# Two gated transformer blocks on eight cores: x's first steps placed ahead of the weight splits, and all five engine orders laid out anew

## The chip, the cores and the metric

One Trainium2 chip, all 8 of its cores. The 16 sequences are split over the cores, two to a core, and no core waits for another. The metric is the device time of the slowest core, in microseconds; lower is better. A TensorE product runs at one of two clocks, 1.2 or 2.4 GHz, and the profile gives the granted clock as a share of the higher one.

## The reference

Two blocks follow each other on x (16 sequences of 256 tokens, 128 channels). Each takes a layer norm of x, computes an attention s and a gate g, and adds s * g to x:

```python
x = L0_attn_y
xn = _layernorm(x, axis=-1)
s = _L0_attn_ref(xn, ...)          # 16 heads of 64: q, k, v, softmax(q k^T / 8) v, output product
g = _silu(_L0_ffn_ref(xn, ...))    # relu(xn w1 + b1) w2 + b2, width 512
x = x + s * g
xn = _layernorm(x, axis=-1)
s = _L1_attn_ref(xn, ...)          # 16 heads of 8, weights binarized: alpha * sign(W)
g = _silu(_L1_ffn_ref(xn, ...))    # ternary W_fc, exact gelu, layer norm, ternary W_proj
x = x + s * g
return x
```

## The kernel before

A core has four *items*: 0 and 1 are its two sequences in the first block, 2 and 3 the same two in the second. The names of the steps carry the item first: `x3` turns item 3's normalized rows into columns, `qk0_1` makes queries and keys of head pair 1 of item 0.

The work is cut into named steps, and four hand-laid lists of names (`TENSOR_ORDER`, `SCALAR_ORDER`, `VECTOR_ORDER`, `POOL_ORDER`) say in which order each engine takes them; an engine never takes a later step first. In `TENSOR_ORDER` the digits behind the @ are the PSUM banks that the step fills. Semaphores tie the lists together: `made(...)` waits for a product, `freed(...)` until a bank has been read out, `done(...)` for a step of another engine. A bank's next user waits until its last one is read out, so the bank digits set waits too.

The first steps of an item: statistics of its rows on VectorE (`stat`, `var`), the power -1/2 on GpSimd (`rstd`), the normalized rows on VectorE (`xn`), their transposition on TensorE (`x`), and a split into a high part (`xh`, ScalarE) and a low part (`xl`, VectorE), since a float32 product is made of three products of such parts. The weights are split in the same way: `wsh`, `wvh`, `wlh` write the high parts on ScalarE, and `wsl`, `wvl`, `wll` the low parts, on VectorE or GpSimd through one helper:

```python
def split_low(eng, e, low, of, high, name):
    eng.wait_ge(*done(name))
    eng.tensor_tensor(low, of, high.bitcast(F32), ALU.subtract).then_inc(step_sems[e], 1)
```

In the first block a head pair goes through `qk` (TensorE), `qh`/`ql` (split of queries and keys, ScalarE and VectorE), `sc` (scores), `mx` (row maxima, VectorE), `ex` (exponentials, ScalarE), `pt` (transposed probabilities, TensorE) copied out by `pc`, `iv`, `wd`, `r`, `rc` (inverses of the sums, widened on GpSimd and transposed), `pv` (weighed values) and `ac` (their product with the inverses). `o` and `z` are the output and gate products, `u` and `upd` add them to x.

In the second block `q` and `k` are read out by `rw` into rows, `tp` and `st` split them by mask for stacks of four heads, `ss` makes scores, `ms` their maxima, `sh` and `sa` add the maxima to the queries, `sx` makes the scores again (keys by queries), `es` takes exponentials, `pw` weighs the values, `bc` copies, `ab` transposes, `nm` divides, `at`, `tc`, `y` are the output product, `h`, `ge`, `hs`, `hv`, `hr`, `hm`, `hn`, `ht`, `hc`, `z` the gate. The ternary weights of that gate come from `cut` (sums of absolute values on TensorE), `cutc`, `under` and `tern` (VectorE); `h` needs `tern0`.

TensorE begins with `warm` steps, products of the identity with itself whose result nobody reads. Loads are issued once at the start by SyncE and ScalarE: the first sequence's rows, then weights, with the second sequence's rows third on SyncE's queue.

Of the kernel before, what the change touches and what calls it, by code (L numbers as in the profile page):

```python
# [35 lines left out]
o0_0@0 sc1_2@12 sc1_1@63 qk1_4@4 qk1_5@5 pt20@7 pt16@0 f1_1@1 v1_0@3 r1_0@4 cut0@6 x2@3 qk1_6@2 qk1_7@5 sc1_3@07
pt21@1 pt19@4 pt18@6 v1_1@3 k2_0@1 q2_0@4 pt17@2 f1_0@6 k2_1@3 sc1_4@12 sc1_5@47 pv1_0@6 pv1_1@0 r1_1@3 q2_1@1 v1_3@6
pt24@4 sc1_7@52 sc1_6@36 r1_2@1 pt23@0 v1_2@4 pt25@7 pt30@5 r1_4@0 h2_1@1 pt22@7 h2_0@6 z1@4 pt29@7 pv1_2@1 pv1_3@6
pt28@4 pt26@3 r1_3@7 pv1_4@1 ss2_1@2504 pt31@7 r1_6@3 pv1_6@6 pt27@1 ss2_0@5743 pv1_7@2 pv1_5@0 r1_5@6 ht2_0@1 sh2_1@4
sh2_0@3 r1_7@7 gb0@5 ss2_3@6014 ht2_1@7 o1_1@3 ss2_2@2517 o1_0@6 sx2_0@0431 z2@5 sx2_1@7260 sh2_2@3 sh2_3@4 ap0@1 w2@5  # L40
# [16 lines left out]
mask0 stat0 var0 xn0 wsl1 wvl0 stat1 xl0 var1 wsl2 xn1 ql0_1 ql0_0 wsl3 ql0_2 mx0 mx3 mx2 mx1 hb0 vc0_1 ql0_3 obc0  # L57
iv0_1 iv0_0 ql0_4 mx5 mx4 ql0_5 pc2 vc0_3 xl1 iv0_2 mean0 mx6 mx7 scale0 pc3 rc0_0 pc5 pc6 ac0_0 ql0_6 pc7 mx9 mx10
ql0_7 mx8 mx11 pc9 iv0_3 iv0_4 ac0_2 pc8 ac0_1 iv0_5 mx15 mx14 mx13 mx12 rc0_3 pc11 ac0_3 iv0_7 pc14 rc0_5 iv0_6 zr0
pc13 ql1_0 gt0 mx17 mx16 ac0_5 ql1_3 ac0_4 iv1_0 ac0_6 ac0_7 ql1_2 ql1_1 u0_1 u0_0 upd0 mx20 stat2 mx19 var2 mx18  # L60
ql1_4 mx21 xn2 vc1_0 ql1_5 iv1_1 fc1_1 iv1_2 cutc0 under0 under1 xl2 mx22 mx23 ql1_6 tern1 tern0 rw2_0 fc1_0 rw2_3
mx24 mx26 mx25 ac1_0 ql1_7 mx27 iv1_3 rw2_2 ac1_1 iv1_4 tp2_2 mx30 mx31 iv1_5 mx29 rc1_2 pc25 mx28 projw0 pc22 hs2_1
hs2_0 zr1 hv2 pc29 iv1_6 ac1_2 hm2 pc30 iv1_7 gt1 rc1_3 ac1_3 ac1_4 ms37 ms39 ms36 ms38 ac1_6 ms34 ms35 ms33 ms32
ac1_5 sa2_1 rc1_7 sa2_0 ac1_7 gbc0 ms46 ms44 ms45 ms47 u1_1 ms42 ms41 ms43 ms40 u1_0 upd1 stat3 var3 zr2 sa2_2 sa2_3
xn3 wc2 gt2 apc0 xl3 wp0 bc2_0 rw3_0 rw3_1 bc2_1 hs3_0 hs3_1 rw3_3 nm2_0 hv3 rw3_2 ms51 ms49 hm3 ms50 ms48 ms53 ms55
# [1203 lines left out]
```

## Time and profile before

| what | value |
|---|---|
| median of 3 runs | 152.85 us (152.77 to 153.0) |
| the profiled execution | 153.05 us |
| span of its slowest core (6) | 151.5 us; the other cores 147.5 to 151.4 |
| TensorE busy | 131.3 us (87%), 1184 products |
| VectorE busy | 115.5 us (76%) |
| ScalarE busy | 101.0 us (67%) |
| GpSimd busy | 44.1 us (29%) |
| DMA | 5.41 MB, nearly all in the first fifth of the span |

The span runs from a core's first to its last instruction; 1.55 us of the profiled execution lie around it. A busy share is a mean over stages that are limited by different things. PE stands for TensorE, DVE for VectorE, ACT for ScalarE, POOL for GpSimd, SP for SyncE.

### The profile page before, as it was taken

To read this page: it belongs to the slowest core of one execution; us is meant where nothing else is said; L and a number is where in the kernel's file an instruction comes from. 1 tells how busy PE (TensorE), PEld (TensorE's weight loads), DVE (VectorE), ACT (ScalarE), POOL (GpSimd) and SP (SyncE) were. 2 spreads that over 40 slices of the span, in tenths; PEclk is the share of its full clock that TensorE was granted. 3 is DMA by queue.
4 is the path that set the end of the run, shared out by engine and by line. 5 is a ranking of instruction groups with operands and counts; after the bars stand their busy time and mean duration, and the time that the engine had idled before them with its cause. 6 is when DMAs were issued, how large, how long until landed. Compare 5 with 4: busy or idle time off the path is not lost.

```text
span 151.5 us, 4568 instructions; the slowest of 8 cores (147.5 to 151.5 us)
## 1 busy us (share of the span) xinstructions
PE 131.3 (87%) x1184; PEld 105.9 (70%) x1184; DVE 115.5 (76%) x285; ACT 101.0 (67%) x279; POOL 44.1 (29%) x59
## 2 busy tenths in 40 slices
...
DMA packets 2903, 5.41 MB, mean 36 GB/s; under 512 B 320, under 2 KB 1344, under 8 KB 2880
## 3 DMA queue, kind: packets, MB, share of 16 engines
...
q14 instruction: 12, 0.10, 0.2%
...
## 4 chain that ended last, share of the span: by engine, by line
PE 73%; issue 8%; DMA 6%; DVE 6%; ACT 3%; SPq 1%; POOL 0%; DVEq 0%; ACTq 0%; POOLq 0%
PE psum L479 10%; PE psum L460 10%; PE psum L449 8%; DMA x_rows<-y 6%; PE psum L525 5%; PE psum L415 5%; PE psum L515 5%; PE psum L416 4%; PE psum L417 4%; PE psum L609 3%; PE psum L467 3%; PE psum L596 2%; PE psum L576 2%; PE psum L586 2%; ACT probs_t L786 2%
## 5 line engine op out<-in xcount | busy, mean ns | idle before, releaser
L780 ACT ACTIVATE probs<-psum,neg_max 128x256 f32<-128x256 f32 x64 | 29.9, 493 | 7.6 <-DVE neg_max L1007 5.9
L1007 DVE TENSOR_REDUCE neg_max<-psum 128x2 f32<-128x512 f32 x32 | 20.8, 682 | 1.9 <-PE psum L449 1.9
L786 ACT ACTIVATE probs_t<-psum 128x512 f32<-128x512 f32 x32 | 16.7, 602 | 7.5 <-PE psum L596 5.7
L368 POOL TENSOR_TENSOR inv_wide<-row_inv,ones 128x256 f32<-128x256 f32 x16 | 9.7, 615 | 36.9 <-DVE row_inv L1026 36.9
L1019 DVE TENSOR_REDUCE max_wide<-psum 128x2 f32<-128x512 f32 x32 | 19.9, 683 | 0.5 <-PE psum L576 0.5
L460 PE MATMUL psum<-ident,probs 128*128 128x128 f32 x128 | 18.6, 277 | 0.6 <-issue 0.5
L460 PEld LDWEIGHTS psum<-ident,probs 128*128 128x128 f32 x128 | 14.2, 141 | 4.0 <-issue 2.9
L479 PE MATMUL psum<-probs_t,v_rows 128*64 128x256 f32 x128 | 15.8, 386 | 0.0
L780 ACT ACTIVATION_READ_ACCUMULATOR probs<-psum,neg_max 128x1 f32 x64 | 14.4, 225 | 0.0
L769 ACT ACTIVATE qk_high<-psum,qk_first_sb 128x256 fp32r<-128x256 f32 x16 | 7.8, 490 | 5.8 <-PE psum L449 3.6
L479 PEld LDWEIGHTS psum<-probs_t,v_rows 128*64 128x64 f32 x128 | 8.5, 136 | 4.6 <-issue 0.8
L415 PE MATMUL psum<-xt_high,qk_high_w 128*128 128x256 f32 x32 | 10.4, 325 | 1.4 <-DVE xt_low L990 1.4
L725 ACT ACTIVATE probs_t<-psum 128x512 f32<-128x512 f32 x18 | 10.6, 622 | 1.4 <-PE psum L460 0.9
L609 PE MATMUL psum<-probs_t,v_pad 128*32 128x256 f32 x128 | 8.6, 383 | 2.9 <-DVE attn_q L1135 1.3
L877 DVE COPY probs_t<-psum 128x512 f32<-128x512 f32 x14 | 9.6, 686 | 1.3 <-PE psum L460 1.2
L449 PE MATMUL psum<-qk_high 64*128 64x256 f32 x64 | 10.2, 312 | 0.0
L346 POOL TENSOR_TENSOR ln_rstd<-ln_var,minus_half 128x2 f32<-128x2 f32 x4 | 3.1, 784 | 24.3 <-DVE ln_var L887 24.3
L416 PE MATMUL psum<-xt_high,qk_low_w 128*128 128x256 f32 x32 | 9.7, 302 | 0.0
L417 PE MATMUL psum<-xt_low,qk_high_w 128*128 128x256 f32 x32 | 9.6, 299 | 0.0
L449 PE MATMUL psum<-qk_high,qk_low 64*128 64x256 f32 x64 | 9.2, 279 | 0.0
L449 PE MATMUL psum<-qk_low,qk_high 64*128 64x256 f32 x64 | 9.1, 278 | 0.0
L997 DVE SCALAR_TENSOR_TENSOR qk_low<-psum,qk_first_sb,qk_high 128x256 fp32r<-128x256 f32 x16 | 7.6, 478 | 1.5 <-ACT qk_high L770 1.5
...
## 6 DMA issues: line engine op xcount, KB each, us to landing
...
```

The lines of the kernel that those rows point to most:

```text
L415: pe.matmul(to, a_high, b_high, start=True, stop=False)
L416: pe.matmul(to, a_low, b_high, start=False, stop=False)
L417: return pe.matmul(to, a_high, b_low, start=False, stop=True)
L449: last = pe.matmul(to[k][:, t * TOKENS:(t + 1) * TOKENS], q_part[own, slot, 0, t * P:(t + 1) * P], k_part[own, slot, 1, :], start=(n == 0) ...
L460: last = pe.transpose(to[:, col:col + P], probs[:, h % RP, qt, kt * P:(kt + 1) * P], ident[:, :])
L479: last = pe.matmul(to[k * DH0:(k + 1) * DH0, 0:TOKENS], v_rows[:, i, kt, h * DH0:(h + 1) * DH0], probs_t[:, (i * HEADS + h) % RT, kt, :], ...
L609: last = pe.matmul(to[k * ROWS:(k + 1) * ROWS, 0:TOKENS], v_pad[:, seq_of(i), kt, h % HEADS, :], probs_t[:, h % RT, kt, :], start=(kt == 0 ...
L725: act.activation(to, src, ACT.Copy).then_inc(out_sem, 1)
L780: last = act.activation(probs[:, h % RP, t, :], src[:, t * TOKENS:(t + 1) * TOKENS], ACT.Exp, bias=neg_max[:, h % RM, t:t + 1], accum_out= ...
L786: act.activation(to, src, ACT.Exp).then_inc(free, 1)
L1007: dve.tensor_reduce(neg_max[:, h % RM, :], src.rearrange("p (t k) -> p t k", t=TILES), AX.X, ALU.max, negate=True).then_inc(own, 1)
L1019: dve.tensor_reduce(max_wide[:, unit1(i, u) % 2, :, at], src.rearrange("p (t k) -> p t k", t=TILES), AX.X, ALU.max, negate=True).then_inc( ...
```

## The change

All four orders are new, and the steps stand on partly different engines. No product of the computation is added or taken away; TensorE has one `warm` step fewer (14 for 15). ScalarE takes on net five read-outs from VectorE (among them `rw2_2`, `rw2_3`, `rw3_0`, `rw3_2`, `rw3_3`), and VectorE takes `tp3_0` and `tp3_1` from GpSimd and gives it `tp2_2`. Piece 0 of the query and key weights is split on VectorE and piece 2 on GpSimd, the other way round than before.

The tiles `attn_q` and `attn1_t` move into the space of `wfc_raw`, with a wait on `tern0` ahead of their first use. Two further ways of dividing by the sums are written into the code (`nr` and `no` steps on GpSimd, inverses sent through DRAM), and both lists that would use them, `ON_POOL` and `BY_DMA`, are empty.

```diff
+ON_POOL = []
+BY_DMA = []
 TENSOR_ORDER = """
-warm0@ warm1@ warm2@ warm3@ warm4@ warm5@ warm6@ warm7@ warm8@ warm9@ warm10@ warm11@ x0@0 warm12@ warm13@ warm14@
+warm0@ warm1@ warm2@ warm3@ warm4@ warm5@ warm6@ warm7@ warm8@ warm9@ warm10@ x0@0 warm11@ warm12@ qk0_0@1 qk0_1@2
...
-wsh0 wsh1 wvh0 wvh1 xh0 wsh2 wlh0 qh0_1 qh0_0 vc0_0 wsh3 qh0_2 qh0_3 ex0 ex3 ex2 ex1 qh0_4 xh1 sg1 qh0_5 pc1 ex5 ex4
+wsh0 xh0 wvh1 wsh1 wvh0 qh0_0 qh0_1 wlh0 wsh3 vc0_2 qh0_2 wsh2 qh0_3 ex3 ex0 ex1 ex2 qh0_4 sum0 xh1 pc2 sum1 qh0_5 ex4
...
-zero0 wsl0 rstd0 wvl1 rstd1 wll0 wd0_1 wd0_0 wd0_2 wd0_3 wd0_4 wd0_5 wd0_7 wd0_6 pre0 wd1_0 rstd2 wd1_1 wd1_2 tp2_1
+zero0 rstd0 wvl1 rstd1 wll0 wsl2 wd0_0 wd0_1 wd0_2 wd0_4 wd0_3 pre0 wd0_5 wd0_6 wd0_7 wd1_0 wd1_1 wd1_2 rstd2 wd1_3
...
-        attn_q = sb("attn_q", [P, TILES, D])
-        attn1_t = sb("attn1_t", [P, TOKENS])
+        attn_q = wfc_raw[:, 0:TILES * D].rearrange("p (t d) -> p t d", t=TILES)
+        attn1_t = wfc_raw[:, TILES * D:TILES * D + TOKENS]
...
                 elif kind == "nm":
                     i, half = n
+                    dve.wait_ge(*done("tern0"))
```

**The start.** On VectorE, from the first sequence's statistics on, the order was the following; `x_rows` are the loaded rows, `xn` the normalized ones, `xt_low` the low part of the transposed ones, `qk_low_w` and `wv_low` low parts of weights.

```order
L970 BN_STATS ln_stats<-x_rows 128x6 x2
L884 BN_AGGR ln_mv<-ln_stats 128x2 x2
L887 TENSOR_SCALAR ln_var<-ln_mv 128x2
L983 TENSOR_SCALAR xn<-x_rows,ln_mv,ln_rstd 128x128 x2
L315 TENSOR_TENSOR qk_low_w<-qk_rest_sb,qk_high_w 128x512
L315 TENSOR_TENSOR wv_low<-wv_raw,wv_high 128x512
L970 BN_STATS ln_stats<-x_rows 128x6 x2
L990 TENSOR_TENSOR xt_low<-psum,xt_high 128x256
```

Now it is this, on the same engine at the same place:

```order
L1024 BN_STATS ln_stats<-x_rows 128x6 x2
L938 BN_AGGR ln_mv<-ln_stats 128x2 x2
L941 TENSOR_SCALAR ln_var<-ln_mv 128x2
L347 TENSOR_TENSOR qk_low_w<-qk_first_sb,qk_high_w 128x512
L1037 TENSOR_SCALAR xn<-x_rows,ln_mv,ln_rstd 128x128 x2
L1044 TENSOR_TENSOR xt_low<-psum,xt_high 128x256
L1024 BN_STATS ln_stats<-x_rows 128x6 x2
L938 BN_AGGR ln_mv<-ln_stats 128x2 x2
L941 TENSOR_SCALAR ln_var<-ln_mv 128x2
L347 TENSOR_TENSOR qk_low_w<-qk_rest_sb,qk_high_w 128x512
L347 TENSOR_TENSOR wv_low<-wv_raw,wv_high 128x512
```

`xt_low` has moved ahead of the second sequence's statistics and of two weight splits, and the split of the first weight piece has come ahead of `xn`. On GpSimd, behind the memsets of the start, the order was:

```order
L315 TENSOR_TENSOR qk_low_w<-qk_first_sb,qk_high_w 128x512
L346 TENSOR_TENSOR ln_rstd<-ln_var,minus_half 128x2
L315 TENSOR_TENSOR wv_low<-wv_raw,wv_high 128x512
L346 TENSOR_TENSOR ln_rstd<-ln_var,minus_half 128x2
L315 TENSOR_TENSOR w_low<-w_raw,w_high 128x512
```

and is now, at the same place of GpSimd's order:

```order
L378 TENSOR_TENSOR ln_rstd<-ln_var,minus_half 128x2
L347 TENSOR_TENSOR wv_low<-wv_raw,wv_high 128x512
L378 TENSOR_TENSOR ln_rstd<-ln_var,minus_half 128x2
L347 TENSOR_TENSOR w_low<-w_raw,w_high 128x512
L347 TENSOR_TENSOR qk_low_w<-qk_rest_sb,qk_high_w 128x512
```

The first `rstd` no longer stands behind a weight split.

**The ternary weights.** On VectorE the steps `cutc`, `under` and `tern` (`cut`, `below`, `fc_t`, `proj_t`) stood among the maxima of the first block's item 1:

```order
L940 TENSOR_SCALAR cut<-psum 128x2
L943 TENSOR_SCALAR cut_neg<-cut 128x2
L944 TENSOR_SCALAR cut<-cut 128x2
L948 TENSOR_SCALAR below<-wfc_raw,cut_neg 128x512
L948 TENSOR_SCALAR below<-wproj_raw,cut_neg 128x512
L990 TENSOR_TENSOR xt_low<-psum,xt_high 128x256
L1007 TENSOR_REDUCE neg_max<-psum 128x2 x2
L997 SCALAR_TENSOR_TENSOR qk_low<-psum,qk_first_sb,qk_high 128x256
L999 SCALAR_TENSOR_TENSOR qk_low<-psum,qk_high 128x256
L952 SCALAR_TENSOR_TENSOR proj_t<-wproj_raw,cut,below 128x512
L952 SCALAR_TENSOR_TENSOR fc_t<-wfc_raw,cut,below 128x512
```

and stand now behind item 1's last `pc` (`pc25`), with read-outs of weighed values between them and the first maxima of item 2 (`max_wide`) behind:

```order
L994 TENSOR_SCALAR cut<-psum 128x2
L997 TENSOR_SCALAR cut_neg<-cut 128x2
L998 TENSOR_SCALAR cut<-cut 128x2
L1094 TENSOR_TENSOR attn_t<-psum,inv_cols 128x256
L1002 TENSOR_SCALAR below<-wproj_raw,cut_neg 128x512
L1002 TENSOR_SCALAR below<-wfc_raw,cut_neg 128x512
L1094 TENSOR_TENSOR attn_t<-psum,inv_cols 128x256
L1006 SCALAR_TENSOR_TENSOR fc_t<-wfc_raw,cut,below 128x512
L1094 TENSOR_TENSOR attn_t<-psum,inv_cols 128x256
L1006 SCALAR_TENSOR_TENSOR proj_t<-wproj_raw,cut,below 128x512
L1073 TENSOR_REDUCE max_wide<-psum 128x2 x4
```

They have moved from the middle of item 1 to its end. `cut0` moved with them on TensorE: it stood ahead of `x2` and stands now behind `pv1_0`. GpSimd's order behind the second row of stacks is now this (`top` and `q_stack` are `tp` and `st` of item 2, `inv_wide` is `wd`, `bias_part` and `x_rows` are `pre1`):

```order
L421 TENSOR_TENSOR top<-qk_first_sb,copy_mask 128x512
L429 TENSOR_TENSOR q_stack<-qk_first_sb,top 128x512
L399 TENSOR_TENSOR inv_wide<-row_inv,ones 128x256
L421 TENSOR_TENSOR top<-qk_rest_sb,copy_mask 128x512
L399 TENSOR_TENSOR inv_wide<-row_inv,ones 128x256
L429 TENSOR_TENSOR q_stack<-qk_rest_sb,top 128x512
L441 TENSOR_TENSOR bias_part<-gate_rows,half_bias 128x256
L446 TENSOR_TENSOR x_rows<-x_rows,bias_part 128x256
```

Before, one `wd` and the second query stack came the other way round, two `wd` and `hr2` stood between the stacks and `pre1`, and VectorE had the `top` of that stack.

## Rows read from the trace of the kernel before

**Rows 1.** Spans and mean granted TensorE clock, two cores.

```profile
core 4: 147.5 us, clock 0.993
core 6: 151.5 us, clock 0.963
```

**Rows 2.** One stretch: us busy on PE, PEld, DVE, ACT, POOL; clock, DMA share, GB/s.

```profile
10.00:15.00 5.00, 3.52 (x17) 3.29 (x18) 3.53 (x10) 2.69 (x6) 2.99 (x3) 0.56 0.97 325
```

**Rows 3.** Instructions in order of time, the start: start us, us, engine, line.

```profile
7.26 1.26 POOL L315 TENSOR_TENSOR qk_low_w<-qk_first_sb,qk_high_w 128x512 fp32r<-128x512 f32 x1 [2.60 <-DVE ln_var L887]
8.48 0.70 POOL L346 TENSOR_TENSOR ln_rstd<-ln_var,minus_half 128x2 f32<-128x2 f32 x1
...
11.89 0.49 DVE L970 BATCH_NORM_STATS2 ln_stats<-x_rows 128x6 f32<-128x128 f32 x2 [0.68 <-DMA x_rows<-y]
...
12.29 0.41 DVE L990 TENSOR_TENSOR xt_low<-psum,xt_high 128x256 fp32r<-128x256 f32 x1
...
12.95 0.55 PE L415 MATMUL psum<-xt_high,qk_high_w 128*128 128x256 f32 x1 [1.44 <-DVE xt_low L990]
```

**Rows 4.** The chain that ended last, its first products: start us, us, what.

```profile
16.27 0.43 PE psum L416
...
18.74 1.63 PE psum L449 x21
...
20.79 0.23 PE psum L416
```

**Rows 5.** Instructions in order of time: VectorE and GpSimd side by side.

```profile
13.06 0.69 DVE L315 TENSOR_TENSOR qk_low_w<-qk_rest_sb,qk_high_w 128x512 fp32r<-128x512 f32 x1
13.27 1.03 POOL L346 TENSOR_TENSOR ln_rstd<-ln_var,minus_half 128x2 f32<-128x2 f32 x1 [0.93 <-DVE ln_var L887]
...
14.27 1.27 POOL L315 TENSOR_TENSOR w_low<-w_raw,w_high 128x512 fp32r<-128x512 f32 x1
14.41 1.47 DVE L983 TENSOR_SCALAR xn<-x_rows,ln_mv,ln_rstd 128x128 f32<-128x128 f32 x2 [0.66 <-POOL ln_rstd L346]
```

**Rows 6.** Instructions in order of time, VectorE, the ternary weights.

```profile
71.01 0.49 DVE L948 TENSOR_SCALAR below<-wfc_raw,cut_neg 128x512 f32<-128x512 f32 x1
...
74.72 0.74 DVE L952 SCALAR_TENSOR_TENSOR fc_t<-wfc_raw,cut,below 128x512 fp32r<-128x512 f32 x1
```

**Rows 7.** The same stretch on GpSimd.

```profile
75.57 1.04 POOL L376 TENSOR_TENSOR top<-qk_rest_sb,copy_mask 128x512 fp32r<-128x512 f32 x1 [4.76 <-ACT qk_rest_sb L820]
```

**Rows 8.** The chain that ended last, steps of TensorE in one saturated stretch.

```profile
91.91 0.32 issue
...
95.56 0.22 PE psum L467 x2
...
96.79 0.59 PE psum L460 x4
97.38 0.44 PE psum L576 x8
97.81 1.88 PE psum L479 x16
...
100.72 0.27 issue
```

**Rows 9.** Instructions in order of time, from `x3` to the last product and update.

```profile
112.93 0.41 PE L427 MATMUL psum<-ident,xn 128*128 128x128 f32 x2 [0.68 <-DVE xn L983]
...
121.09 1.28 POOL L384 TENSOR_TENSOR qk_high_w<-qk_rest_sb,top 128x512 fp32r<-128x512 f32 x1
```

**Rows 10.** The same view, the end.

```profile
147.12 1.20 PE L636 MATMUL psum<-wp_t,attn_t 128*128 128x128 f32 x4 [1.02 <-ACT attn_t L867]
```

**Rows 11.** Groups by line and shape: busy us, mean ns of one.

```profile
L1019 DVE TENSOR_REDUCE max_wide<-psum 128x2 f32<-128x512 f32 x32 | 19.9, 683 | 0.5 <-PE psum L576 0.5
...
L786 ACT ACTIVATE probs_t<-psum 128x512 f32<-128x512 f32 x32 | 16.7, 602 | 7.5 <-PE psum L596 5.7 <-PE psum L609 1.7
...
L837 ACT ACT_TABLE_LOAD x2 | 2.6, 1283 | 0.0
```

More of the change, by code:

```diff
@@ L36 @@
[L36 to L40, printed above, removed]
@@ L41 @@
-x3@2 sx2_2@3640 pw2_0@5 h3_0@7 q3_0@1 k3_0@2 pw2_1@5 h3_1@0 q3_1@3 k3_1@6 sx2_3@1257 ab2_0@0 pw2_2@4 ss3_0@6102 w3@7
-pw2_3@4 ss3_1@3521 sh3_0@7 ht3_1@0 ht3_0@6 ab2_1@4 ss3_2@5103 z3@6 at2@2 sx3_0@4730 sh3_1@5 y2@2 sh3_2@6 ss3_3@4135
-sx3_1@2067 pw3_0@4 sx3_2@1605 sh3_3@2 pw3_1@3 sx3_3@7452 ab3_0@6 pw3_2@1 pw3_3@3 ab3_1@0 at3@7 y3@4
+warm0@ warm1@ warm2@ warm3@ warm4@ warm5@ warm6@ warm7@ warm8@ warm9@ warm10@ x0@0 warm11@ warm12@ qk0_0@1 qk0_1@2
+warm13@ v0_2@3 qk0_2@4 qk0_3@5 sc0_1@67 sc0_0@01 v0_1@2 x1@3 ob0@4 qk0_4@7 pt0@5 pt3@0 sc0_2@21 pt2@4 qk0_5@6 v0_3@5
@@ new lines @@
+z1@5 q2_0@7 sc1_6@10 pv1_1@2 pv1_3@5 pv1_0@6 r1_0@7 cut0@2 pt26@1 pt29@0 r1_3@3 pt27@4 r1_2@7 pv1_2@2 r1_5@1
+ss2_0@6345 h2_0@7 r1_4@2 pt28@0 h2_1@1 pt31@5 pv1_4@4 pv1_5@6 ss2_1@7315 r1_6@2 pt30@0 r1_7@4 sh2_0@6 w2@2 pv1_7@5
+pv1_6@0 ss2_3@4312 sh2_1@5 o1_0@7 ht2_0@0 sx2_1@6152 o1_1@4 ht2_1@7 sh2_3@0 gb0@3 ss2_2@6412 z2@0 sx2_0@7351 pw2_1@2
+sh2_2@6 x3@4 sx2_3@5072 pw2_0@1 k3_0@6 q3_0@3 sx2_2@4751 h3_0@2 ab2_0@0 w3@6 pw2_3@3 h3_1@7 ss3_1@4063 q3_1@2 k3_1@7
+ap0@4 ss3_0@6134 sh3_1@2 pw2_2@0 sx3_1@7562 ab2_1@1 sh3_0@0 ss3_3@3456 at2@7 pw3_1@1 sx3_0@0237 y2@5 sh3_3@1
@@ L44 @@
+ss3_2@6245 sx3_3@3014 pw3_0@7 ht3_0@6 sh3_2@2 ht3_1@3 ab3_0@5 sx3_2@4716 pw3_3@2 z3@0 pw3_2@3 ab3_1@5 at3@1 y3@4
 """.split()
 SCALAR_ORDER = """
-wsh0 wsh1 wvh0 wvh1 xh0 wsh2 wlh0 qh0_1 qh0_0 vc0_0 wsh3 qh0_2 qh0_3 ex0 ex3 ex2 ex1 qh0_4 xh1 sg1 qh0_5 pc1 ex5 ex4
-rc0_1 pc0 sum0 pc4 sg0 sg3 sum1 ex6 qh0_6 ex7 sg2 absp0 fc0_1 rc0_2 qh0_7 ex9 ex10 ex8 fc0_0 ex11 pc10 ex15 ex14 ex12
-ex13 pc12 qh1_0 rc0_4 th0 pc15 vc0_2 qh1_3 ex17 ex16 rc0_6 rc0_7 qh1_2 qh1_1 ex20 qh1_4 ex19 ex18 qh1_5 ex21 pc16 pc20
@@ L54 @@
+es52 es55 tc2 bc3_1 es49 es50 es48 hn3 es51 es60 es63 es62 hc3_0 es61 es58 es56 bc3_3 es57 es59 th3 bc3_2 tc3
 """.split()
 VECTOR_ORDER = """
[L57 to L65, printed above, removed]
```

125 lines of the change are left out of this document (93 added, 32 removed).

## The prediction

> **What bounds the kernel now.** I read the cores first. Core 6 sets the span with 151.5 us, and core 4 needs 147.5 with a clock nearer to full [rows 1]. From the first scores on, the cores agree: on core 6 these begin at 18.7 [rows 4], on core 4 at 15.6, and a core that gets there earlier ends earlier by nearly as much. So the kernel has three parts: a start that is paced by x's chain and the clock, a long middle in which TensorE never rests, and an end in which it waits for other engines.
>
> The start, in order of time: GpSimd spends 1.26 us on a weight split before the first power, at 8.48 [rows 3]. The low part of x's columns stands on VectorE behind the second sequence's statistics, which wait for their load until 11.89; it comes at 12.29, and the first queries at 12.95, after 1.44 us of idle TensorE [rows 3]. The clock is at 0.56 there on the mean [rows 2], so mostly at the lower level, 1.2 GHz: a three-pass product of 512 columns is paced at 0.43 us a pass at 16.27 and at 0.23 at 20.79 [rows 4].
>
> The middle runs from 18.7 to `x3` at 112.93 [rows 4, 9], 94.2 us in which gaps such as 0.32 and 0.27 are the largest, with 0.68 ahead of `x3` [rows 8, 9]. The end takes from 112.93 to the last product at 147.12, 34.2 us [rows 9, 10], and 4.4 more to the span's end.
>
> **The start, changed.** `rstd0` no longer waits for a split, and `xl0` no longer for the load. Core 6's variance is ready at 7.2; VectorE then has the first split (0.69), GpSimd the power. These two meet. The row for it is the second power, which took 1.03 beside a split on VectorE where the first took 0.70 [rows 3, 5]; so I take 1.03, `xn0` from 8.4 to 9.0, `x0` 9.1, `xh0` and `xl0` until 10.4, and the first queries at 10.65 instead of 12.95.
>
> The scores do not win all of these 2.3 us by themselves. `sc0_1` needs `ql0_1`, and ahead of that VectorE now has the second sequence's statistics, which still begin at 11.89 [rows 3]: then statistics and variance (1.1), two splits at 0.7 and two `ql` at 0.75, 15.9 in all, and 0.25 to TensorE: 16.15 at the earliest. TensorE itself has four `qk`, a warm product and one `v` step before the scores: at the lower clock (six passes of 256 columns, 1.28 a step) until 17.5, at the higher one well before 16. I take 16.5, between the two: **2.2 us gained**, with 16.15 and 17.5 as bounds.
>
> **The middle, changed.** TensorE's products are the same, and at `x3` it has done one `pw` more (1.0) and `ap0` less (0.14): **+0.9**. Ahead of `x3` it waits about as now: from the end of `o1_1` the row update, statistics, power and `xn3` need 6.3 us and lie beside 5.7 us of products (`ht2_1`, `sh2_3`, `gb0`, `ss2_2`, `z2`, `sx2_0`, `pw2_1`, `sh2_2`). The wait ahead of `x2` shrinks, since 7.8 us of products now lie between `o0_0` and it, and the stretch behind `x1` loses small waits: **-0.6** for both, which may be nothing.
>
> One stretch gets worse, from `cut0` to `o1_0`, because the ternary weights now come at the last moment. TensorE has there 6 `pt` at 0.59, 6 `r` at 0.22, 5 `pv` at 0.94 (1.88 for two), 3 `ss` at 0.44 [rows 8] and 2.1 for five small steps, 12.9 together. VectorE must in the same stretch do `cutc`, two `under` and two `tern` [rows 6], seven `ac`, two `hs`, `hv`, `projw` and eight `ms` at 0.62 (19.9 for 32) [rows 11]: about 13.3. It starts 0.1 later and hands back 0.25 to 0.5 later, so TensorE waits some 1.0, where it now waits 0.6 (0.32, 0.27): **+0.4**.
>
> The port that VectorE and GpSimd share adds to that. When `xn1` began 0.14 after GpSimd's split, its two instructions took 1.47 instead of 0.6, until the split had ended [rows 5]: 0.87 lost. Today the ternary steps lose nothing in this way, as GpSimd rests for 4.76 us around them [rows 7]. After the change it is in its longest row of work there (`tp2_0`, `st2_0`, `wd1_4`, `tp2_2`, `wd1_7`, `st2_2`, `pre1`). Four steps of VectorE, two `under` and two `tern`, can each wait for the rest of a GpSimd instruction of 0.6 to 1.28 us [rows 7, 9]. Below: nothing, if VectorE comes first each time. Above: 1.28 once and 0.6 three times, 3.1. I take **+1.8**, nearer to the upper end, since GpSimd's work is continuous there.
>
> The Trainium skill, "SBUF — State Buffer", Who interferes with whom, says that the pair of ports is an exclusive lock: a VectorE instruction with two SBUF inputs or in a two-port mode and a GpSimd one that reads SBUF do not share, the second to issue waits for the first's end. By that rule each of the four steps pays a whole instruction, and the time would be 152.8. Both collisions of [rows 5] agree with it.
>
> **The end, changed.** Counted from `x3`, with the same durations: `xl3` is ready at 1.5 as now, `rw3_1` ends at 3.6 on VectorE, `rw3_0` at 4.2 on ScalarE, and VectorE's two `tp3` come beside GpSimd's `pre2`, so `st3_1` and `st3_0` are done at about 7 where the second one now ends at 9.4 (121.09 plus 1.28, less 112.93) [rows 9]. ScalarE then loads the gelu table, does both `ge3`, loads exp again (1.28 each [rows 11]) and reads out `rw3_2` and `rw3_3` until 11.3; GpSimd's two `tp3` and two `st3` behind it end at 15.0. `ss3_3` follows at 15.2. Four maxima at 0.62 later comes `sh3_3` (18.6), with `sa3_3` 19.7, four more maxima beside `sx3_3` (20.5), `pw3_0`, `sh3_2` at 22.8, `sx3_2` at 24.2, exponentials at 0.6 [rows 11], `z3` from 25.6, `pw3_2` 27.4, `bc3_2` 28.6, `ab3_1` 29.2, `at3` 30.9, `y3` 32.3. The collision of `tp3_0` with `st3_1` adds 0.3: 32.6 for 34.2, **-1.6**. No step of this walk has slack for a late semaphore, so 34.2 is the upper bound. Its lower bound is 31.6, since about 0.7 of it are hand-overs.
>
> The extra waits on `tern0` cost nothing: by this count that step is done more than 20 us ahead of the first `nm`. If it came late, `ab2_0` would hold its bank. The empty lists build nothing.
>
> **The sum.** -2.2 + 0.9 - 0.6 + 0.4 + 1.8 - 1.6 = -1.3, a span of 150.2; with 1.55 around it 151.75, where the profiled execution took 153.05. This lies 0.2 above the median of 152.85, so the forecast on that scale is 151.5. Changes within 0.2% (0.3 us) could not be told from none.
>
> **Rivals.**
> 1. *The ports do not meet.* VectorE comes first or the times shift by 1 us: the 1.8 fall away, 149.7. For it: at a few hundred ns it is open which is first. Against it: seven GpSimd steps in a row.
> 2. *VectorE becomes the bound from `cut0` to `o1_0`* and the kernel is slower. It loses the full 3.1 to the ports, 1.3 more than in the sum, and each of its 27 steps there pays another 0.08 between steps, 2.2: 155.0 at most, 153.6 with a third of that paid by other slack. It decides from 1.7 us beyond the forecast on. For it: 13.3 against 12.9 leaves no slack. Against it: VectorE's queue follows TensorE's there, so that part of each loss is hidden.
> 3. *The change doesn't do what it says.* It names more warm-up products and has 14 for 15. If the lower clock lasts as long as now, the scores come at 17.5: 152.5. Against it: TensorE works without a break from 10.65 on, where it now rests from 11.5 to 12.95.
> 4. *Gains and losses cancel*, 152.6 to 153.1, as with the full price of the ports.
>
> **Chances.** Forecast 0.42 (150.6 to 152.3), rival 1 0.25, rival 2 0.15, rival 3 0.08, rival 4 0.10. Forecast, rival 1 and most of rival 3 are faster by over 0.2%: 0.74; rival 4 and the rest of 3 about the same: 0.11; slower 0.15. The range for 8 in 10 leaves out the top of rival 2 and the bottom of rival 1: 148.9 to 153.4.
>
> **What would show it.** Right: the first `qk` near 10.65 and the scores at 16.2 to 17.5 on the slowest core; `xn0` not before `rstd0` at 1.03; `under` and `tern` longer than 0.49 and 0.74 beside GpSimd, and a wait of TensorE for `tern0` at the first `h`; `x3` near 113; `y3` 32 to 33 us later. Wrong: scores after 18, gaps of several us in the middle that nobody named, above all where a list waits for a bank, or an end of 34 us or more.

## The result, and the profile after

The changed kernel takes 157.28 us (median; 156.9 to 159.2) where the kernel before, beside it on the same chip, took 152.81: a ratio of 1.028, with an interval of 1.025 to 1.031. It is slower by 2.8%; the forecast was 151.5. In some executions, of any kernel, the cores of one die run longer at a lower clock; ratios leave these out, e7 and e11 below had too few others for one, and the profiles of e4, e7 and e11 are of such executions.

The cores of the changed kernel, us from the first to the last instruction and mean granted clock (its profiled execution took 156.9):

```profile
core 0: 148.0 us, clock 0.984
...
core 4: 154.9 us, clock 0.927
```

Before, the cores lay between 147.5 and 151.5 [rows 1]. Now the best is nearly as good and the slowest 3.4 us worse. The page's row of the granted clock, 40 slices of core 4's span in tenths, shows where:

```profile
PEclk9965999999999999999999999959999999956975
```

There is a dip at the start, and there are two that no core had before: in the middle and near the end. The windows of core 4 (us busy on PE, PEld, DVE, ACT, POOL, then the clock, DMA share, GB/s):

```profile
9.30:16.00 6.70, 6.13 (x26) 5.58 (x26) 3.97 (x13) 4.99 (x11) 3.29 (x3) 0.50 1.02 329
...
98.00:101.00 3.00, 1.51 (x18) 0.72 (x13) 2.58 (x9) 0.99 (x2) 0.00 (x0) 1.00 0.03 5
101.50:104.70 3.20, 3.20 (x17) 3.20 (x16) 1.30 (x4) 0.03 (x1) 0.00 (x0) 0.50 0.00 0
104.90:108.00 3.10, 3.10 (x33) 2.85 (x32) 0.78 (x2) 2.79 (x4) 0.00 (x0) 1.00 0.00 0
...
128.00:135.40 7.40, 5.48 (x62) 3.29 (x62) 6.58 (x18) 5.77 (x12) 1.96 (x3) 1.00 0.01 3
135.60:142.30 6.70, 6.44 (x46) 4.57 (x46) 3.72 (x9) 3.36 (x7) 0.00 (x0) 0.50 0.05 14
```

Ahead of each dip TensorE rests: it works 1.51 of 3.0 us and 5.48 of 7.4. Behind that the clock is at 1.2 GHz (0.50), while TensorE works nearly without a break. What it costs stands in the chain that ended last, where products of one shape are met at both levels (`o` is L575, `pw` L659, `x3` L472, `y3` L686):

```profile
17.08 1.63 PE psum L494 x24
...
100.99 3.35 PE psum L575 x16
...
105.52 1.98 PE psum L575 x16
...
113.47 0.37 PE psum L472 x2
...
136.66 1.93 PE psum L659 x16
...
142.50 1.00 PE psum L659 x16
...
150.48 1.21 PE psum L686 x4
```

`o1_0` took 3.35 where `o1_1` took 1.98, `pw3_0` 1.93 where `pw3_3` took 1.00. On core 0, whose clock stays up until 143 us, first scores to `x3` takes 94.79 and `x3` to `y3` 35.21; on core 4 it is 96.42 and 37.05. By this comparison 1.6 and 1.85 us of core 4's time are the clock.

By stages, core 4 against core 6 before: first scores 17.0 for 18.67 (-1.7); to `x3` 96.4 for 94.27 (+2.15, of which the clock 1.6); to `y3` 37.05 for 34.18 (+2.9, of which the clock 1.85 and the list 1.0); behind it 4.4 as before. Sum +3.4. Without the two late dips the slowest core would have come out where it was before, as the list's own losses of 0.5 and 1.0 eat the start's gain.

The rests have three makes. First the collisions that the prediction spoke of (core 4, timeline rows by engine):

```profile
85.52 0.88 DVE L997 TENSOR_SCALAR cut_neg<-cut 128x2 f32<-128x2 f32 x1
87.15 1.49 DVE L1002 TENSOR_SCALAR below<-wfc_raw,cut_neg 128x512 f32<-128x512 f32 x1
88.90 0.88 DVE L1006 SCALAR_TENSOR_TENSOR fc_t<-wfc_raw,cut,below 128x512 fp32r<-128x512 f32 x1
...
86.91 1.45 POOL L429 TENSOR_TENSOR q_stack<-qk_rest_sb,top 128x512 fp32r<-128x512 f32 x1
...
89.12 0.51 PE L626 MATMUL psum<-k_stack,q_stack 32*128 32x256 f32 x8 [1.04 <-DVE attn_t L1094]
90.03 0.47 PE L604 MATMUL psum<-fc_t,xt_high 128*128 128x512 f32 x1 [0.40 <-DVE fc_t L1006]
```

`under0`, 0.49 us in [rows 6], takes 1.49: it began 0.24 behind the start of GpSimd's `st2_2` and ended 0.3 behind its end; TensorE waits 1.04 and 0.40 ahead of `ss2_0` and `h2_0`. The Trainium skill, "SBUF — State Buffer", Who interferes with whom, calls the shared pair of ports a lock that the second to issue waits for; these rows agree. Second, `o1_0` comes 0.82 behind `sh2_1` with nothing to wait for that the profile names:

```profile
99.75 0.41 PE L636 MATMUL psum<-ident,max_wide 128*128 128x128 f32 x2 [0.66 <-DVE max_wide L1073]
100.99 1.22 PE L575 MATMUL psum<-wo_t,attn_t 128*128 128x128 f32 x6 [0.82 <-issue]
```

There the trace has ten wait instructions of `o1_0` on TensorE's sequencer, most of them 0.106 us apart; that all had long been satisfied is what e7 below tries. Third, the waits behind `x3`:

```profile
114.73 1.07 PE L659 MATMUL psum<-probs_t,v_pad 128*32 128x256 f32 x16 [0.24 <-issue]
115.73 0.39 PE L585 MATMUL psum<-xt_high,sk_t 128*128 128x256 f32 x1
...
122.14 0.51 PE L626 MATMUL psum<-qk_high_w 32*128 32x256 f32 x8 [1.59 <-POOL qk_high_w L429]
...
125.00 0.51 PE L626 MATMUL psum<-qk_high_w 32*128 32x256 f32 x8 [0.93 <-DVE alpha_p L987]
...
130.12 0.51 PE L626 MATMUL psum<-qk_high_w 32*128 32x256 f32 x8 [0.24 <-issue]
...
135.81 0.80 PE L646 MATMUL psum<-q_shifted,qk_high_w 32*128 32x256 f32 x8 [0.96 <-DVE max_wide L1073]
```

Core 0 has the same rests and no dip:

```profile
95.00:98.00 3.00, 1.51 (x17) 0.97 (x15) 2.57 (x8) 1.42 (x2) 0.00 (x0) 1.00 0.02 5
98.00:101.00 3.00, 3.00 (x32) 2.70 (x31) 2.06 (x4) 0.96 (x3) 0.00 (x0) 1.00 0.00 0
```

So the same rests are followed by a fall on some cores and not on others, and the metric takes the slowest of eight. That the rests are the cause is tried by the experiments.

### The profile page after: what moved, and what is told of

Read it like the earlier page. It is cut to its first block, busy times and chain, and to the rows that moved or that the text cites. A ratio compares the mean times of both kernels' runs of the same rounds, so it can differ in the third digit from the quotient of the medians.

```text
span 154.9 us, 4569 instructions; the slowest of 8 cores (148.0 to 154.9 us)
## 1 busy us (share of the span) xinstructions
PE 133.9 (86%) x1182; PEld 109.1 (70%) x1182; DVE 112.5 (73%) x278; ACT 105.2 (68%) x287; POOL 44.5 (29%) x58
## 4 chain that ended last, share of the span: by engine, by line
PE 74%; DVE 9%; issue 8%; DMA 4%; ACT 2%; POOL 1%; DVEq 0%; ACTq 0%; POOLq 0%
PE psum L494 9%; PE psum L508 9%; PE psum L527 8%; PE psum L575 6%; PE psum L460 5%; PE psum L563 5%; PE psum L461 5%; PE psum L462 5%; PE psum L659 5%; DMA qk_first_sb<-qk_first 4%; DVE max_wide L1073 3%; PE psum L515 2%; PE psum L646 2%; PE psum L611 2%; PE psum L585 2%
## 5 line engine op out<-in xcount | busy, mean ns | idle before, releaser
L399 POOL TENSOR_TENSOR inv_wide<-row_inv,ones 128x256 f32<-128x256 f32 x16 | 10.3, 641 | 40.0 <-DVE row_inv L1080 28.1
L836 ACT ACTIVATE probs_t<-psum 128x512 f32<-128x512 f32 x32 | 17.2, 601 | 5.1 <-PE psum L646 5.0
L508 PE MATMUL psum<-ident,probs 128*128 128x128 f32 x128 | 17.9, 275 | 0.0
L830 ACT ACTIVATION_READ_ACCUMULATOR probs<-psum,neg_max 128x1 f32 x64 | 13.7, 214 | 0.0
L775 ACT ACTIVATE probs_t<-psum 128x512 f32<-128x512 f32 x18 | 10.8, 605 | 1.5 <-PE psum L508 0.5
L659 PE MATMUL psum<-probs_t,v_pad 128*32 128x256 f32 x128 | 9.4, 415 | 0.8 <-issue 0.8
L575 PE MATMUL psum<-wo_t,attn_t 128*128 128x128 f32 x64 | 9.2, 308 | 0.8 <-issue 0.8
L441 POOL TENSOR_TENSOR bias_part<-gate_rows,half_bias 128x256 f32<-128x256 f32 x4 | 3.1, 776 | 22.6 <-DVE gate_rows L1227 22.6
L575 PEld LDWEIGHTS psum<-wo_t,attn_t 128*128 128x128 f32 x64 | 8.6, 218 | 1.3 <-issue 1.0
```

Source lines behind the costliest of these rows:

```text
L508: last = pe.transpose(to[:, col:col + P], probs[:, h % RP, qt, kt * P:(kt + 1) * P], ident[:, :])
L575: last = pe.matmul(to[:, 0:D], attn_t[:, i, p, t * P:(t + 1) * P], wo_t[:, p, :], start=(p == 0), stop=(p == PAIRS - 1))
L659: last = pe.matmul(to[k * ROWS:(k + 1) * ROWS, 0:TOKENS], v_pad[:, seq_of(i), kt, h % HEADS, :], probs_t[:, h % RT, kt, :], start=(kt == 0 ...
L830: last = act.activation(probs[:, h % RP, t, :], src[:, t * TOKENS:(t + 1) * TOKENS], ACT.Exp, bias=neg_max[:, h % RM, t:t + 1], accum_out= ...
L836: act.activation(to, src, ACT.Exp).then_inc(free, 1)
```

## The experiments

This table counts, in each profiled execution, the cores whose clock fell between the first scores and `x3`, and between `x3` and shortly before `y3` (around `y3` it falls in every kernel, before too); one execution each. The two durations are those of cores without a fall in that stretch.

| kernel | median us | ratio to before (interval) | fell, middle | fell, end | to `x3` | to `y3` |
|---|---|---|---|---|---|---|
| before | 152.8 | | 0 | 0 | 94.2 | 34.1 |
| changed | 157.28 | 1.028 (1.025 to 1.031) | 3 | 5 | 94.8 | 35.2 |
| e1 both filled | 153.69 | 1.003 (0.999 to 1.008) | 0 | 0 | 95.1 | 36.0 |
| e2 middle filled | 156.48 | 1.020 (1.012 to 1.028) | 0 | 4 | 95.0 | 35.2 |
| e3 end filled | 155.50 | 1.017 (1.011 to 1.023) | 4 | 0 | 95.0 | 36.0 |
| e4 ternary early | 156.44 | 1.026 (1.018 to 1.034) | 0 | 8 | 94.9 | none |
| e5 start alone | 152.65 | 0.997 (0.993 to 1.001) | 0 | 0 | 94.4 | 34.1 |
| e6 end mended | 155.11 | 1.010 (1.003 to 1.018) | 0 | 2 | 95.0 | 35.6 |
| e7 one wait | 154.76 | none | 3 | 5 | 94.0 | 35.2 |
| e8 start, warm | 150.88 | 0.988 (0.985 to 0.990) | 0 | 0 | 94.2 | 34.1 |
| e9 rest added | 152.57 | 0.998 (0.995 to 1.002) | 0 | 2 | 95.6 | 34.2 |
| e10 start, waits | 149.54 | 0.975 (0.969 to 0.982) | 0 | 0 | 93.8 | 33.2 |
| e11 ports apart | 157.54 | none | 6 | 3 | 94.9 | 35.2 |
| e12 changed, waits | 154.38 | 1.006 (1.002 to 1.011) | 1 | 7 | 94.1 | 34.0 |
| e13 longer rest | 153.98 | 1.005 (1.001 to 1.009) | 6 | 2 | 96.7 | 34.2 |
| e14 products instead | 153.12 | 0.999 (0.995 to 1.003) | 0 | 0 | 96.6 | 34.2 |

**Filling the rests (e1, e2, e3).** The edit writes products of the identity with itself into a bank of the next step, which that step overwrites (`(4, 1)` is four products into the second bank of the step):

```diff
+FILL = {'ss2_0': (4, 1), 'h2_0': (1, 0), 'sh2_1': (2, 0), 'o1_0': (3, 0), 'ss3_1': (6, 0), 'ss3_0': (3, 1), ...
...
+                if name in FILL:
+                    count, k = FILL[name]
+                    b = banks_of[name][k]
+                    if bank_uses[b].index((name, k)):
+                        pe.wait_ge(bank_free[b], bank_uses[b].index((name, k)))
+                    for _ in range(count):
+                        pe.matmul(psum[:, b, 0:P], ident[:, :], ident[:, :], start=True, stop=True)
```

> The changed kernel with idle identity products on TensorE where it rests: 10 of them in the middle (ahead of ss2_0, h2_0, sh2_1, o1_0) and 23 behind x3, each 0.22 us, none longer than the rest it fills; their results are overwritten. Clock theory: TensorE's rests let the granted clock fall to half for 3.4 or 6.8 us on some of the cores, and the slowest core adds up what that costs (core 4: 1.65 in the middle, 1.85 behind x3). Then no core shows the lower clock between its first scores and about 143 us; first scores to x3 take 94.8 us and x3 to y3 35.2 on every core, the slowest core needs at most 17.0 + 94.8 + 35.2 + 4.4 = 151.4, and the run 153.3. Rival, waits: the new lists are slow by their own waits and the lower clock is incidental (or comes of load, so that more products make it worse). Then 157 us or more.

> The same fill-in products in the middle alone (10). Clock theory: no lower clock between the first scores and x3, where three of eight cores had it; behind x3 it still falls on about half of the cores. Slowest core 17.0 + 94.8 + 37.05 + 4.4 = 153.3, the run about 155.2. Rival, waits: 157.

> The same fill-in products behind x3 alone (23). Clock theory: x3 to y3 is 35.2 on all cores, the middle is still 96.5 on two or three cores; slowest core 17.0 + 96.4 + 35.2 + 4.4 = 153.0, the run about 154.9. Rival, waits: 157 or more.

Measured: 153.69, 156.48 and 155.50, against 153.3, 155.2 and 154.9 expected. Each fill takes away the falls of its own stretch and no others, and more work on TensorE makes the kernel 3.6 us faster. The rival's 157 is out. The 23 products behind `x3` also cost 0.8 there (36.0 for 35.2). e2 came out 1.3 above its sum, which stood on core 4's fall: its core 1 had the lower clock behind `x3` for 13.7 and 3.4 us and took 39.7 to `y3`.

**The ternary weights back (e4).** Only `cut0`, `cutc`, `under` and `tern` stand where they stood:

```diff
-v1_1@1 x2@6 ...
+v1_1@1 cut0@2 x2@6 ...
...
-... ql1_5 fc1_1 iv1_3 pc22 xl2 mx24 mx25 ql1_7 pc23 ql1_6
+... ql1_5 fc1_1 cutc0 iv1_3 pc22 under0 under1 xl2 mx24 mx25 ql1_7 pc23 ql1_6 tern0 tern1
...
```

> The ternary weights undone alone: cut0, cutc, under and tern stand again among the maxima of item 1, as before the change, with no fill-in products. If the collisions of under and of cutc's second instruction with GpSimd make TensorE rest ahead of ss2_0 and h2_0 (1.04 and 0.40 us on core 4), both rests go, and first scores to x3 takes 94.8 less 0.5 to 1.4 on a core whose clock does not fall there. Clock theory: the falls that follow that rest (core 6, 87.8 us) go too, those behind the rest at sh2_1 and o1_0 stay possible, and the end is as bad as now: 155.5 to 157. Rival, the collisions alone make the change slow: 155.5 or less with the same falls of the clock.

The rests ahead of `ss2_0` and `h2_0` went and no core fell in the middle, but first scores to `x3` stayed at 94.9, where 93.4 to 94.3 had been expected. The time was lost earlier, from `cut0` and `x2` on, where VectorE now has these steps. The first `pv` of item 1, in the changed kernel (core 0, first scores at 13.57) and in e4 (core 1, first scores at 13.94):

```profile
77.95 2.81 PE L527 MATMUL psum<-probs_t,v_rows 128*64 128x256 f32 x24
...
80.03 2.81 PE L527 MATMUL psum<-probs_t,v_rows 128*64 128x256 f32 x24
```

It comes 66.1 us behind the first scores for 64.4. Of this 0.4 is `cut0` itself, which moved along; the other 1.3 is about what the two rests (1.04 and 0.40) had been. So putting the steps back gains nothing, and what the collisions cost by themselves this run doesn't show. The rival needed 155.5 or less; the run took 156.44.

**The ports kept apart (e11).** GpSimd's order only:

```diff
-... tp2_0 st2_0 wd1_4 tp2_2 wd1_7 st2_2 pre1 wd1_6 hr2 ...
+... tp2_0 st2_0 wd1_4 wd1_7 wd1_6 hr2 tp2_2 st2_2 pre1 ...
```

> The changed kernel with GpSimd's tp2_2, st2_2 and pre1 moved behind hr2 (about 9 us later), so that GpSimd rests while VectorE makes the ternary weights; nothing else changed. The prediction's term for the shared port: cut_neg falls from 0.88 to 0.2, under0 from 1.49 to 0.5 and tern from 0.88 to 0.74; TensorE's rest ahead of ss2_0 and h2_0 (1.04 and 0.40) shrinks by 1 us or more, and if the middle pays for the collisions, first scores to x3 falls from 94.8 to 93.8 or less on cores without a lower clock there. Rival, another engine takes up the time: the rests shrink but 94.5 to 95.0 stays. The end as in the changed kernel, so the run is 155 to 157.

Core 4, which kept its clock (timeline, `ss2_0`, `h2_0`, then what happens 8 us later):

```profile
84.49 0.51 PE L626 MATMUL psum<-k_stack,q_stack 32*128 32x256 f32 x8
85.05 0.47 PE L604 MATMUL psum<-fc_t,xt_high 128*128 128x512 f32 x1
...
92.27 2.40 DVE L1012 TENSOR_SCALAR proj_tw<-proj_t,qk_first_sb 128x128 f32<-128x128 f32 x4
...
94.38 0.51 PE L626 MATMUL psum<-k_stack,q_stack 32*128 32x256 f32 x8 [0.74 <-POOL q_stack L429]
...
96.17 0.41 PE L636 MATMUL psum<-ident,max_wide 128*128 128x128 f32 x2 [1.28 <-DVE max_wide L1073]
```

The rests at `ss2_0` and `h2_0` are gone, but `ss2_3` now waits 0.74 for the stack that was moved, GpSimd's row meets `projw0`, which takes 2.40 (0.87 in the changed kernel), and the rest at `sh2_1` grows from 0.66 to 1.28. The middle stays at 94.9, as the rival said, and the run, 157.54, lies a little above the expected 155 to 157. Six cores fell behind the longer rests in this one execution. The time had moved, so this run too doesn't show what the collisions cost by themselves.

**The waits (e7, e12).** e7 edits `o` alone; e12 has also `sh` and `pw` wait for their last read-out, and `sh`, `sx`, `pw` for their bank first:

```diff
-                pe.wait_ge(loaded["wo"], 16)
-                for p in range(PAIRS):
-                    pe.wait_ge(*freed(f"pv{i}_{p}"))
+                if i == 0 and t == 1:
+                    pe.wait_ge(loaded["wo"], 16)
+                pe.wait_ge(*freed("pv" + [k for k in VECTOR_ORDER if k.startswith(f"ac{i}_")][-1][2:]))
```

> The changed kernel with one edit: the output products o wait for the last read-out ac of VectorE alone, in place of one wait instruction for each of eight pv steps and one for wo; the order is the same. In the changed kernel o1_0 starts 0.82 us behind sh2_1 while ten wait instructions go by at 0.106 us each, all of them long satisfied. Theory, the waits themselves cost this: the rest ahead of o1_0 falls to 0.1 to 0.2 and x3 comes 0.3 to 0.7 earlier; falls of the clock right behind it (cores 4 and 7, at 101 and 98 us) become rare, those behind ss2_0 and behind x3 stay; the run 155.5 to 157. Rival, o1_0 waits for something else: the rest stays at 0.8, time as the changed kernel.

> The changed kernel, its lists untouched, with the fewer and re-ordered wait instructions on TensorE. If the waits cost 0.106 each behind the last-ending one: 94.0 from first scores to x3 and 33.2 to 34.4 from x3 to y3 on cores without a lower clock there (94.8 and 35.2 in the changed kernel). The rests that are left (1.6 ahead of ss3_1, 0.9 ahead of ss3_0 and of sx3_3) still let the clock fall on some cores: the run 153.5 to 155.5. Rival, the forecast of 32.6 for the end was missed by the waits alone: 32.6 or less.

In e7, core 2, `o1_0` follows `sh2_1` at once, and first scores to `x3` falls from 94.8 to 94.0:

```profile
97.10 0.41 PE L636 MATMUL psum<-ident,max_wide 128*128 128x128 f32 x2 [0.66 <-DVE max_wide L1073]
97.49 0.68 PE L575 MATMUL psum<-wo_t,attn_t 128*128 128x128 f32 x4
```

So these waits made the rest, and the rival is out. No core fell behind `o1_0` any more; the three that fell did so at 87 to 90 us, behind the other rest. The run, 154.76, came out below the expected 155.5 to 157. e12 came out at 94.1 and, on the one core that kept its clock to the end, 33.95: both as expected of the waits, and short of the 32.6 of the prediction.

**The end (e6).** `ap0` and its read-outs leave the row of maxima; 10 fill-in products stand in the middle and 13 behind `x3`:

```diff
-... h3_1@7 ss3_1@4063 q3_1@2 k3_1@7 ap0@4 ss3_0@6134
+... h3_1@7 ap0@4 ss3_1@4063 q3_1@2 k3_1@7 ss3_0@6134
...
-... hs3_0 ms52 ms54 ms55 apc0 ms53 wp0 hs3_1 ...
+... apc0 wp0 hs3_0 ms52 ms54 ms55 ms53 hs3_1 ...
```

> The changed kernel with the fill-in products in the middle, five sorts of them behind x3 (13 products), and one step moved there: ap0 stands ahead of ss3_1, in bank 4, and its read-outs apc0 and wp0 ahead of hs3_0, where VectorE waits anyway, no longer among the maxima. If VectorE's row of maxima sets the end (so that ss3_0's wait of 0.93 for apc0 and the 0.8 of apc0 and wp0 are lost there), x3 to y3 falls from 35.2 to between 33.9 and 34.5; the fill-in products give back up to 0.7 of it. With no lower clock before 143 the slowest core needs 17.2 + 95.0 + 34.7 + 4.4 = 151.3, the run 153.0. Rival, GpSimd's stacks or ScalarE set the end: 35.2 or more, the run 153.5 to 154.

35.6 and 155.11: a miss on both, with the first inside the rival's 35.2 or more; two cores still fell. `ss3_0` waited 1.13 us where it had waited 0.93 (core 5):

```profile
120.55 0.51 PE L627 MATMUL psum<-qk_high_w 32*128 32x256 f32 x8 [1.13 <-DVE max_wide L1081]
```

Its banks (6, 1, 3, 4) were filled by `ss3_1` (4, 0, 6, 3), so it has to wait for three maxima whatever `apc0` does. That VectorE's maxima set the end by their length was not shown. That they do it through the banks is read from the list and this row; no run changed the banks alone.

**The start alone (e5), and with more products (e8).** The lists of the changed kernel up to just ahead of the first scores, then those of before; e8 adds `FILL = {'x0': (5, 0), 'qk0_0': (2, 0)}`.

> The start of the change alone: each engine takes the changed lists up to the steps just ahead of the first scores (TensorE as far as qk0_3), and from there the lists of before, with the steps already done left out. Clock theory: no lower clock between the start and about 144 us on any core. Slowest core: first scores at 17.5 at the latest, 94.2 to x3, 34.1 to y3, 4.4: a span of 150.2, the run 151.9, faster than before by 0.7%. Rival, the start gives nothing by itself (the slowest core's first scores as late as now, or the gain is lost where the two lists meet): 153.

> The kernel with the start alone, and more products at its beginning: five identity products ahead of x0 and two ahead of qk0_0, where TensorE rests 0.6 to 2.2 us and 0.6 to 0.9 us. Clock theory: the cores whose first rows come late, which set the time, then keep the full clock from the first products on or lose it for 3.4 us at most; their first scores come at 16.2 to 17.0 for 17.0 to 17.5, the run 151.1 to 151.7. Rival, the lower clock at the start is set by what lies further back, or the products delay x0: no gain on the kernel with the start alone, 151.9 or more.

e5 missed: 152.65, not clearly faster. Its late cores, 2 and 7, had the lower clock from 9.4 and 9.1 us on for 6.8 us, and their first scores came at 17.8 and 18.0. With seven more products no core had a dip, the latest first scores came at 16.8, and 150.88 is faster than before by 1.2%. It was the products that the start lacked: e5 and e8 differ in nothing else.

**A rest by itself (e9, e13, e14).** To e8, which keeps its clock, only a rest ahead of `o1_0` is added, or the same delay made of products:

```diff
+                for _ in range(14 if (i, t) == (1, 0) else 0):    # e13: 24
+                    pe.wait_ge(const_ready, 4)
+FILL = {..., 'o1_0': (10, 0)}                                     # e14, without the waits
```

> The kernel with the start and its extra products (which showed no lower clock between the start and 141 us on any core), with one rest added: 14 more wait instructions, all long satisfied, ahead of o1_0, about 1.5 us at 0.106 each, and nothing else changed. Clock theory, a rest of TensorE alone lets the clock fall: on about half of the cores or more the clock is at half for 3.4 us just behind o1_0's rest, and there first scores to x3 takes 1.2 to 1.7 more than on the others (94.3 plus 1.0 to 1.5 on those without a fall, 96.7 to 97.4 with one); the run 152.5 to 154.5. Rival, the falls of the changed kernel came of something else in its lists: no fall in the middle on any core, 95.3 to 95.8 on all, the run 151.9 to 152.4.

> The kernel with the start and its extra products, with 24 more wait instructions ahead of o1_0 in place of the 14 before: there 1.15 us of rest came out, since the waits begin while o1_1 still runs, and no clock fell, so that run settled nothing: the rests ahead of the falls of the changed kernel added up to 1.4 to 1.5 us. Now the rest is 2.2 us in one piece. Clock theory, a rest of that length alone lets the clock fall: half clock for 3.4 us right behind o1_0's rest (at 106 to 109 us) on half of the cores or more; first scores to x3 96.5 to 96.8 on the others and 97.8 to 98.6 on those. Run 153.5 to 155.5. Rival, the falls come of something else in the changed lists: no fall there on any core, 96.5 to 96.8 on all, run 153 to 153.4.

> The same kernel with the same delay at the same place, but made of work: ten identity products (2.2 us) ahead of o1_0 in place of the 24 waits. Clock theory: no lower clock there on any core, 96.2 to 96.8 from first scores to x3 on all, the run 152.8 to 153.3. Rival, a delay at this place costs more than its length whatever it is made of: the same times and the same falls as with the longer rest.

The rests that came out, `o1_0` on core 2 of e9:

```profile
104.49 0.68 PE L590 MATMUL psum<-wo_t,attn_t 128*128 128x128 f32 x4 [1.15 <-DVE max_wide L1095]
```

and on core 5 of e13:

```profile
105.12 1.13 PE L590 MATMUL psum<-wo_t,attn_t 128*128 128x128 f32 x8 [2.26 <-issue]
```

Ten more waits made 1.11 us more of rest. Behind the 1.15 no core fell, and 95.6 and 152.57 are what the rival of e9 had said (95.3 to 95.8, 151.9 to 152.4) within 0.2; by itself that run speaks against the clock theory. Behind the 2.26 the clock fell on six cores of eight, at 105 to 106 us, and nowhere else ahead of `x3`: 98.1 to 98.4 to `x3` on these six, 96.7 and 96.8 on the two others. Core 5 of e13 (windows, columns as above):

```profile
103.00:106.00 3.00, 0.88 (x8) 0.91 (x9) 2.48 (x4) 0.00 (x0) 0.00 (x0) 1.00 0.00 0
106.50:109.70 3.20, 3.20 (x20) 2.75 (x20) 1.39 (x6) 1.10 (x3) 0.00 (x0) 0.50 0.02 5
```

and of e14:

```profile
104.00:107.00 3.00, 3.00 (x28) 3.00 (x29) 2.49 (x4) 0.00 (x0) 0.00 (x0) 1.00 0.00 0
107.00:110.00 3.00, 3.00 (x32) 2.75 (x31) 1.31 (x6) 1.32 (x3) 0.00 (x0) 1.00 0.02 5
```

The same delay as work: 96.4 to 96.8 on all eight cores, no fall. Over ten executions each, 43 of 80 cores of e13 have a mean clock below 0.975, 3 of e14 and 4 of e9. So a rest of TensorE by itself can let the clock fall, and the products behind it then pay for it a second time. In e9 and in e13 two cores each also fell behind `x3` (at 121 and 133, and at 135 us), where the list is that of before and e8 and e14 had no fall; no run shows why. The Trainium skill, "TensorE: Matmul & The Clock Gate", A second HAM failure mode: psum-queue depth-cycling, tells of another kernel in which many short idles between groups of products made the clock swing between its two levels; this case agrees, as in the changed kernel rests of 0.2 to 1.6 us with products between them were followed by falls.

**Together (e10).** e8 with the waits of e12.

> The kernel with the start and its extra products, and fewer wait instructions on TensorE: o, sh and pw wait for the last of their read-outs alone (they come from one engine, in order), and sh, sx and pw wait for their bank ahead of it, so that the wait that ends last stands last. If each wait behind the last-ending one costs 0.106 us, x3 to y3 shrinks from 34.1 to between 32.5 and 33.5, first scores to x3 by 0.2 to 0.5, and the run is 149.3 to 150.3 where the kernel with the start and its extra products took 150.9. Rival, the waits lie beside the latency of the semaphores: 34.1, and no gain.

149.54: faster than before by 2.5% (1.8 to 3.1); the changed kernel's median lies 7.7 us above it. 93.8 and 33.2 are inside the expected ranges, and its eight cores keep within 2.1 us:

```profile
core 3: 147.0 us, clock 0.981
...
core 7: 144.9 us, clock 0.989
```

## Why the prediction was wrong

The prediction missed by 5.8 us, on the other side of the kernel before. Step by step:

- **The start, -2.2** was near: -1.7. The moved steps did what was said (core 4):

```profile
7.32 0.70 POOL L378 TENSOR_TENSOR ln_rstd<-ln_var,minus_half 128x2 f32<-128x2 f32 x1 [2.65 <-DVE ln_var L941]
7.49 0.69 DVE L347 TENSOR_TENSOR qk_low_w<-qk_first_sb,qk_high_w 128x512 fp32r<-128x512 f32 x1 [0.33 <-ACT qk_high_w L775]
8.12 0.60 DVE L1037 TENSOR_SCALAR xn<-x_rows,ln_mv,ln_rstd 128x128 f32<-128x128 f32 x2
...
10.61 0.55 PE L460 MATMUL psum<-xt_high,qk_high_w 128*128 128x256 f32 x1 [0.57 <-DVE xt_low L1044]
```

The first `qk` came at 10.61 (10.65 forecast). That is in part luck: `rstd0` took 0.70 and not 1.03, as it came first and there was no collision with the split, and most of these 0.3 us were lost again between `x0` and the end of `xl0`. The scores came at 17.0, between the 16.5 taken and the bound of 17.5, as the lower clock lasted 6.8 us on this core, as before: in this the third rival was right.

- **The middle, +2.5** (0.9 - 0.6 + 0.4 + 1.8) came out at +2.15, and `x3` at 113.43 for "near 113", but by luck: 1.6 of it was the clock, on which no term stood, and without a fall the middle lost 0.5. From the first scores to `x3`, core 6 before and core 0 now (windows: the stretch, its length, then TensorE's busy time):

```profile
18.67:112.93 94.26, 92.17 (x832) 76.65 (x832) 82.36 (x202) 70.42 (x224) 22.68 (x30) 1.00 0.01 4
...
13.57:108.36 94.79, 91.16 (x846) 77.17 (x846) 81.56 (x200) 72.30 (x225) 26.09 (x33) 1.00 0.07 19
```

TensorE's rests grew by 1.5 (2.1 to 3.6), near the 1.6 of the three terms for waits, but 0.82 of them are the wait instructions of `o1_0`, which had no term. The term that was mis-sized is that of the products: TensorE was busy 1.0 less, not 0.9 more, and why is not shown. Of the collisions, the four steps named lost 1.3 and `cut_neg`, which wasn't named, 0.7; as the time moved in e4 and e11, no run shows how much of the +1.8 reached `x3`. Also, the largest gap of the middle before was 0.49, ahead of `x2`, and not 0.32.

- **The end, -1.6** is the step that failed: it came out at +1.0 on cores that kept their clock and at +2.9 on core 4. Two things were wrong in it. The walk itself gave 32.6 and the list takes 35.2: `k3_0` stands behind `sx2_3` and `pw2_0` and starts at 2.3 us after `x3`, not with `xl3` at 1.5, so the stacks end at 8.0 and not 7; `ss3_3` stands behind `sh3_0` and comes at 16.7, not 15.2; `sx3_3` waits 0.96 for a bank that the maxima of `ss3_2` free. These are waits for banks and places in a list that the walk left out. About 1.2 of them are wait instructions (e12: 33.95). And 34.2 as the upper bound had no price for the clock: on core 4 another 1.85 went to products at the lower clock behind the rests.
- **The clock** behind the first scores had no term in the sum, and no reason was given for that; on core 4 it cost 1.6 + 1.85 = 3.45 us, about as much as the kernel lost (3.4). It was seen as a matter of the start: "a start that is paced by x's chain and the clock, a long middle in which TensorE never rests". The prediction counted products and the longest waits, and not how the new lists gather several rests in one place. It had the price, 0.43 against 0.23 us a pass [rows 4], and spent it only ahead of the first scores.
- **The rivals.** The second, slower through VectorE with 153.6 to 155.0, had the sign and not the mechanism (two thirds of its 3.5 us would be 153.8, not 153.6). None of the four let the clock fall later on. That a range of 148.9 to 153.4 missed 157.28 follows from this: no bound in it held a second price of a rest.

What stays open: why the same rests let the clock fall on core 4 and not on core 0; which rests are short enough, as the kernel before has rests of 1.28 and 1.00 behind `x3` (core 6) and no fall there; and how much of the end the banks alone are worth.
